# Expert bias folded into mean-shifted weights, x added where sums leave PSUM, gate weights' halves side by side, pieces re-placed

**Profiler page.** The page is one execution under the profiler, slowest core; times in us unless marked ns, Lnnn a source line. Parts: engine busy times, 40 slices in busy tenths (PEclk is TensorE's granted clock), DMA queues, the critical chain, the costliest instruction groups (busy, mean ns, idle before and its releaser), DMA issues.

```text
span 1660.8 us, 30190 instructions
## 1 busy us (share of the span) xinstructions
PE 1505.9 (91%) x10883; PEld 1249.6 (75%) x10883; DVE 1051.3 (63%) x2457; ACT 1140.0 (69%) x3298; POOL 1142.8 (69%) x1058
## 2 busy tenths in 40 slices
PE   4699998999988998999989999899998999989967
PEld 3587886778777887777867788678786788877854
DVE  4457565676756766476655866567675676646665
ACT  2589886786767767686766867678676776767630
POOL 1386779665796667955787666975679666786560
PEclk8799999999999999899999999999999999999987
DMA  5200100010100101001010010001010000100000
GB/s 168 65 16 13 41 27 15 9 34 22 35 15 6 38 21 33 15 15 41 10 33 13 24 35 19 24 14 34 22 35 14 8 25 20 33 16 27 8 7 13
DMA packets 80322, 44.05 MB, mean 27 GB/s; under 512 B 21826, under 2 KB 78508, under 8 KB 80046
## 3 DMA queue, kind: packets, MB, share of 16 engines
q1 hardware_dynamic: 79484, 41.83, 9.0%
q10 hardware_dynamic: 690, 0.29, 0.1%
HBM read 32.39 MB, written 9.18 MB: 25 GB/s over the span
## 4 chain that ended last, share of the span: by engine, by line
PE 58%; POOL 17%; DVE 11%; ACT 9%; issue 4%; DMA 1%; SPq 0%; POOLq 0%; DVEq 0%; ACTq 0%
PE o_ps L1314 15%; PE l_ps L1244 7%; PE s_ps L1228 6%; PE s_ps L1230 6%; POOL a_lo L599 6%; PE s_ps L1229 5%; ACT w_all L718 5%; PE aux L1228 5%; PE aux L1229 5%; PE aux L1230 5%; DVE a_all L907 2%; PE aux L1412 2%; ACT a_hi L741 2%; POOL ra L584 2%; DVE v_all L894 2%
## 5 line engine op out<-in xcount | busy, mean ns | idle before, releaser
L599 POOL TENSOR_TENSOR a_lo<-a_all,a_hi 128x512 fp32r<-128x512 f32 (+2 forms) x640 | 711.0, 1125 | 383.2 <-ACT a_hi L741 382.6
L907 DVE TENSOR_TENSOR a_all<-s_ps,w_all 128x512 f32<-128x512 f32 (+3 forms) x768 | 422.7, 554 | 498.4 <-PE s_ps L1230 484.0
L718 ACT ACTIVATE w_all<-l_ps,bias 128x128 f32<-128x128 f32 x2304 | 628.6, 386 | 61.5 <-PE l_ps L1244 60.8
L741 ACT ACTIVATE a_hi<-a_all 128x512 fp32r<-128x512 f32 (+2 forms) x640 | 365.5, 591 | 311.5 <-DVE a_all L907 309.1
L1314 PE MATMUL o_ps<-a_hi,v_all 128*128 128x512 f32 (+2 forms) x1280 | 476.5, 377 | 48.6 <-POOL a_lo L599 48.4
L1314 PEld LDWEIGHTS o_ps<-a_hi,v_all 128*128 128x128 f32 x1280 | 245.2, 192 | 100.2 <-POOL a_lo L599 67.5
L1228 PE MATMUL s_ps<-q_hi,xt_hi 128*128 128x512 f32 (+3 forms) x768 | 289.7, 377 | 13.8 <-DVE a_all L907 13.6
L1230 PE MATMUL s_ps<-q_hi,xt_lo 128*128 128x512 f32 (+3 forms) x768 | 268.8, 350 | 0.0
L1229 PE MATMUL s_ps<-q_lo,xt_hi 128*128 128x512 f32 (+3 forms) x768 | 268.6, 350 | 0.0
L1314 PE MATMUL o_ps<-a_lo,v_all 128*128 128x512 f32 (+2 forms) x640 | 233.8, 365 | 0.0
L1228 PEld LDWEIGHTS s_ps<-q_hi,xt_hi 128*128 128x128 f32 x768 | 147.2, 192 | 31.7 <-issue 12.7
(11 more groups left out here) (172 smaller groups left out, 2364.7 us busy)
## 6 DMA issues: line engine op xcount, KB each, us to landing
mt<-m_scratch SPq DMA_DIRECT2D x62, 128.0 KB, 2.0
nt<-n_scratch SPq DMA_DIRECT2D x62, 128.0 KB, 2.6
tx<-in_L_attn_x SPq DMA_DIRECT2D x9, 512.0 KB, 4.3
out<-yn SPq DMA_DIRECT2D x16, 256.0 KB, 2.2
yx<-in_L_attn_x SPq DMA_DIRECT2D x7, 512.0 KB, 4.2
ea<-ea_scratch SPq DMA_DIRECT2D x126, 16.0 KB, 1.9
eb<-eb_scratch SPq DMA_DIRECT2D x126, 6.0 KB, 1.8
ea_scratch<-tx SPq DMA_DIRECT2D x15, 128.0 KB
```

Of the source, the lines that this page charges most:

```text
L599: pool.tensor_tensor(a_lo[r][:, 0:t1 - t0], a[r][:, 0:t1 - t0], a_hi[r][:, 0:t1 - t0].bitcast(F32), ALU.subtract).then_inc(a_lo_done, 1)
L718: last = act.activation(w[k][:, W_AT[j] + dd, :].rearrange("p (f c) -> p f c", f=2), l_ps[:, :, slot * HF:(slot + 1) * HF], ACT.Exp, bias= ...
L741: act.activation(a_hi[r][:, 0:t1 - t0], a[r][:, 0:t1 - t0], ACT.Copy).then_inc(a_hi_done, 1)
L907: dve.tensor_tensor(a[(n * NG + g) % NA][:, 0:t1 - t0], s_ps[:, g % 2, 0:t1 - t0], w[n % 2][:, at:at + (t1 - t0) // P, :].rearrange("p i n ...
```

**Old kernel.**

| what | value |
|---|---|
| median of 3 runs | 1660.3 us (1659.88 to 1661.54) |
| the profiled execution | 1662.63 us, its span 1660.8 us |
| TensorE matmul busy | 1505.9 us, 91% of the span |
| ScalarE busy | 1140.0 us, 69% |
| GpSimd busy | 1142.8 us, 69% |
| VectorE busy | 1051.3 us, 63% |
| chain that ended last | PE 58%, POOL 17%, DVE 11%, ACT 9%, issue 4% |
| mean granted TensorE clock | 0.961 of full speed |
| matmuls | 10883 |

**Reference program.**

```python
x = x + attention(layernorm(x), ...)
x = x + experts(layernorm(x), ...)

# attention, 8 heads
q, k, v = x @ Wq.T, x @ Wk.T, x @ Wv.T          # per head, 128 wide
g   = -softplus(x @ Wg.T + bg);  G = cumsum(g)
lam = softplus(x @ Wdl.T + Lparam)              # 12 levels per head
A   = (q @ k.T) * scale * exp(G_t - G_s) * lam[t, level(t - s)]   # s <= t
out = (A @ v) @ Wo.T + x
return layernorm(out) * ln_g + ln_b

# experts, 8 of them, the best two count
gate = softmax(x @ Wg + bg);  keep and renormalize the top 2
y    = einsum('bsi,eoi->bseo', x, We) + be
return einsum('bseo,bse->bso', y, gate_sparse)
```

**Patch.**

- Expert bias: each expert piece was four matmuls, the first of which put the bias into PSUM (a tile of ones against a tile of bias rows). It is now three. The normed rows x2 are raised by one (their shift becomes `mean * rs + 1`), and to each expert's weights the same number is added along the input, `(be - sum of weights) / 128`, so that the product with the raised rows brings the bias. The gate's bias row has the column sums of the gate weights subtracted.
- x in the attention output: the sums begin with the matmul of the "lo" part alone, and the "hi" part is added on VectorE in the instruction that takes the sums out of PSUM (a copy becomes an addition).
- Gate logits: per tile of 128 tokens, three matmuls of 8 columns become one of 16 and one of 8, and VectorE adds the halves in one more operation.
- Banks of the pieces: `_until` begins at -1000 and -999. The start-up pieces all had the first bank; they now alternate.
- A dozen table entries (V, Y, T, H, z, gate, up, dev1) move by a few places; the start-up gets weight-shifting operations on VectorE, an early Exp on ScalarE, and other small loads.

```diff
-_count, _until = [0, 0], [-2, -1]
+_count, _until = [0, 0], [-1000, -999]
...
-                    dve.tensor_copy(yt[:, cols], o_ps[:, cols]).then_inc(y_done, 1)
+                    dve.tensor_tensor(yt[:, cols], o_ps[:, cols], xt_hi[b % 2][:, cols].bitcast(F32), ALU.add).then_inc(y_done, 1)
...
-                    for part, src in enumerate((xt_hi, xt_lo)):
-                        pe.matmul(o, identr[:, :], src[b % 2][:, f * HALF:(f + 1) * HALF], start=(part == 0),
-                                  stop=True, skip_group_check=True)
+                    pe.matmul(o, identr[:, :], xt_lo[b % 2][:, f * HALF:(f + 1) * HALF], start=True, stop=True,
+                              skip_group_check=True)
...
-                        last = three(o[:, i * E:(i + 1) * E], x2t_hi[:, tok], x2t_lo[:, tok], fwg_hi[:, :], fwg_lo[:, :])
+                        both = o[:, 2 * i * E:(2 * i + 2) * E]
+                        pe.matmul(both, x2t_hi[:, tok], fwg2[:, :], start=True, stop=True, skip_group_check=True)
+                        last = pe.matmul(both[:, 0:E], x2t_lo[:, tok], fwg2[:, 0:E], start=False, stop=True,
+                                         skip_group_check=True)
...
-                    pe.matmul(o, onesr[:, :], be2[:, cols], start=True, stop=False)
-                    three(o, x2t_hi[:, tok], x2t_lo[:, tok], wet_hi[:, cols], wet_lo[:, cols],
-                          start=False).then_inc(aux_full, 1)
+                    three(o, x2t_hi[:, tok], x2t_lo[:, tok], wet_hi[:, cols], wet_lo[:, cols]).then_inc(aux_full, 1)
...
                 def second_deviation(b, part):
                     deviation(b, part, e_ve2, e_rs2, e["ve2"], e["rs2"])
-                    shift(part, e_mv2, e_rs2, e_sh2, e["sh2"])
+                    tiles = tiles_of(part)
+                    pool.tensor_tensor(e_sh2[:, tiles], e_mv2[:, 0, tiles], e_rs2[:, tiles], ALU.mult).then_inc(e["ms2"], parts(part))
+                    pool.wait_ge(e["ms2"], upto(b, part))
+                    pool.tensor_scalar(e_sh2[:, tiles], e_sh2[:, tiles], 1.0, None, ALU.add).then_inc(e["sh2"], parts(part))
...
+                dve.wait_ge(s_we, 16)
+                dve.tensor_reduce(wsum, we_v, AX, ALU.add).then_inc(s_wes, 1)
+                dve.wait_ge(s_wes, 1)
+                dve.scalar_tensor_tensor(shift_e, wsum, -1.0, be_t, ALU.mult, ALU.add).then_inc(s_wes, 1)
+                dve.wait_ge(s_wes, 2)
+                dve.scalar_tensor_tensor(we_v, shift_e[:, :, None].broadcast_to([P, E, P]), 1.0 / D, we_v, ALU.mult,
+                                         ALU.add).then_inc(s_wes, 1)
```

More of the change, by code:

```diff
@@ L37 @@
 NLOG = LV * H + H
-BE = 33
-BEK = P
 SCALE = 1.0 / np.sqrt(np.float32(P))
@@ L136, in program @@
         wet_lo = sb("wet_lo", [P, E * P], F32R)
[L137 to L141, removed]
+        fwg2 = sb("fwg2", [P, 2 * E], F32R)
         wcat_hi = sb("wcat_hi", [P, NLOG], F32R)
@@ L152, in program @@
                    m_dram, n_dram, ea_dram, eb_dram, cst, mask, m, c, negm, identb, identr, rows,
-                   wet_hi, wet_lo, fwg_hi, fwg_lo, be2, onesr, wcat_hi, wcat_lo)
+                   wet_hi, wet_lo, fwg2, wcat_hi, wcat_lo)
 MEAN_VAR = 6
@@ L170 @@
 NE_ROWS = NLV * H
-NGATE = 17
+NGATE = 18
 CHAIN_TILE = 6
@@ L175 @@
 Q_AT = {6: 0, 20: 1}
-V_AT = {10: 0, 26: 1, 36: 2, 42: 3}
+V_AT = {11: 0, 26: 1, 36: 2, 46: 3}
 Q_OUT = {11: 0, 21: 1}
-V_HIGH = {9: 0, 28: 1, 39: 2, 45: 3}
-V_LOW = {17: 0, 32: 1, 41: 2, 49: 3}
+V_HIGH = {9: 0, 28: 1, 37: 2, 45: 3}
+V_LOW = {18: 0, 32: 1, 41: 2, 49: 3}
 EXPAND_A, EXPAND_B = 10, 21
-PE_MORE = {6: [('Y', 0)], 22: [('Y', 1)], 100: [('T', 0)], 118: [('Z', 0)], 120: [('T', 1)], 122: [('X', 0)],
+PE_MORE = {12: [('Y', 0)], 21: [('Y', 1)], 92: [('T', 0)], 118: [('Z', 0)], 120: [('T', 1)], 122: [('X', 0)],
            130: [('Z', 1), ('X', 1)], 142: [('L', 0)], 182: [('G', 0)], 202: [('EL', 0)], 214: [('EL', 1)],
[3 rows of a table removed]
[3 rows of a table added]
 DVE_MORE = {5: [('t_stat', 0), ('t_stat', 1)], 13: [('t_stat', 2), ('t_stat', 3)], 17: [('o', 1), ('stat1', 0)],
@@ L190 @@
             81: [('stat2', 0)], 88: [('stat2', 3)], 89: [('stat2', 1)], 93: [('stat2', 2)], 97: [('mean2', 0)],
-            109: [('t_low', 0)], 121: [('z', 0)], 125: [('t_low', 1)], 129: [('x_low', 0)], 137: [('x_low', 1)],
-            140: [('z', 1)], 145: [('gate', 0)], 152: [('gate', 1)], 161: [('gate', 2)], 169: [('gate', 3)],
+            101: [('t_low', 0)], 121: [('z', 0)], 125: [('t_low', 1)], 129: [('x_low', 0)], 133: [('z', 1)],
+            137: [('x_low', 1)], 145: [('gate', 0)], 152: [('gate', 1)], 169: [('gate', 2), ('gate', 3)],
             173: [('softplus', 0), ('softplus', 1)], 177: [('guard', 0)], 185: [('sums', 0)], 189: [('decay', 0)],
             193: [('log', 0)], 197: [('log', 1)], 205: [('l_low', 0)], 221: [('up', 0)],
[3 rows of a table removed]
[3 rows of a table added]
             381: [('o', 0)]}
-ACT_MORE = {16: [('y', 0)], 24: [('y', 1)], 100: [('t_high', 0)], 120: [('t_high', 1)], 121: [('x_high', 0)],
+ACT_MORE = {13: [('y', 0)], 24: [('y', 1)], 92: [('t_high', 0)], 120: [('t_high', 1)], 124: [('x_high', 0)],
             128: [('x_high', 1)], 136: [('abs', 0)], 140: [('num', 0)], 156: [('exp', 0)], 162: [('ln', 0)],
             186: [('lnl', 0)], 204: [('l_high', 0)], 220: [('l_high', 1)]}
[L202 to L206, removed]
+POOL_MORE = {32: [('dev1', 0)], 37: [('xb', 0)], 41: [('t_dev', 0)], 44: [('xb', 1)],
+             48: [('apply1', 0), ('apply1', 1)], 49: [('scale', 0)], 52: [('apply1', 2), ('apply1', 3)],
+             56: [('add', 0)], 60: [('scale', 1)], 61: [('add', 1)], 69: [('t_apply', 0)], 73: [('t_apply', 1)],
+             77: [('t_apply', 2)], 81: [('t_apply', 3)], 93: [('dev2', 0)], 96: [('apply2', 0)], 97: [('apply2', 1)],
+             101: [('apply2', 2)], 104: [('apply2', 3)], 273: [('total', 0)], 369: [('total', 1)]}
 TOKEN_PIECES = ("T", "Z", "G", "EL")
@@ L254, in main_stage @@
                m_dram, n_dram, ea_dram, eb_dram, cst, mask, m, c, negm, identb, identr, rows,
-               wet_hi, wet_lo, fwg_hi, fwg_lo, be2, onesr, wcat_hi, wcat_lo):
+               wet_hi, wet_lo, fwg2, wcat_hi, wcat_lo):
     with ExitStack() as ctx:
@@ L288, in main_stage @@
         onesq = sb("onesq", [P, P])
-        mhalf = sb("mhalf", [P, NC])
+        mhalf, mhalf_exp = sb("mhalf", [P, NC]), sb("mhalf_exp", [P, NC])
         tx = sb("tx", [P, NC, P])
@@ L321, in main_stage @@
         wot = a_all[:, 0:WD]
-        ones, neg = first_use(4 * WD, P), first_use(4 * WD + P, P)
+        ones, neg, minus = (first_use(at, P) for at in (4 * WD, 4 * WD + P, 3 * WD))
         wcr_t, fwg = first_use(4 * WD + 2 * P, NLOG), first_use(4 * WD + 2 * P + NLOG, E)
         W1 = NT * P
-        wv, we, be_rows = (first_use(W1 + i * WD, WD) for i in range(3))
+        wv, we = (first_use(W1 + i * WD, WD) for i in range(2))
+        be_t, wsum, shift_e = (first_use(W1 + 2 * WD + i * E, E) for i in range(3))
+        be8 = first_use(W1 + 2 * WD + 4 * E, P, E)
+        we_v = we.rearrange("p (e c) -> p e c", e=E)
         wcr = first_use(W1 + 4 * WD, P, NLOG)
@@ L338, in main_stage @@
         mask_in, n_in = sem("mask_in"), sem("n_in")
-        s_qk, s_vo, s_small, s_we, s_cst, s_ones = (sem(n) for n in ("s_qk", "s_vo", "s_small", "s_we", "s_cst", "s_ones"))
-        s_lw, s_row = sem("s_lw"), sem("s_row")
+        s_qk, s_vo, s_we, s_cst, s_ones = (sem(n) for n in ("s_qk", "s_vo", "s_we", "s_cst", "s_ones"))
+        s_lw, s_row, s_exp = sem("s_lw"), sem("s_row"), sem("s_exp")
         s_consts, s_m, s_wot, s_wotc, s_n, s_wet = (sem(n) for n in ("s_consts", "s_m", "s_wot", "s_wotc", "s_n", "s_wet"))
         s_hi, s_lo, s_mst, s_nst = (sem(n) for n in ("s_hi", "s_lo", "s_mst", "s_nst"))
-        s_cat, s_rows, s_fwg, s_be, s_ones_r, s_wetc = (sem(n) for n in ("s_cat", "s_rows", "s_fwg", "s_be", "s_ones_r",
-                                                                           "s_wetc"))
+        s_cat, s_rows, s_fwg, s_wes, s_wetc = (sem(n) for n in ("s_cat", "s_rows", "s_fwg", "s_wes", "s_wetc"))
         e_in, m_in = ([sem(f"{n}{k}") for k in range(2)] for n in ("e_in", "m_in"))
@@ L352, in main_stage @@
                                         "el_lo stored").split()}
-        e = {k: sem(f"e_{k}") for k in ("x_in xb st1 mv1 ve1 rs1 r0 r1 x1 st2 mv2 ve2 rs2 sh2 x20 x21 hi gate gexp gates "
+        e = {k: sem(f"e_{k}") for k in ("x_in xb st1 mv1 ve1 rs1 r0 r1 x1 st2 mv2 ve2 rs2 ms2 sh2 x20 x21 hi gate gexp gates "
                                         "chain total").split()}
@@ L606, in deviation @@
                     pool.wait_ge(s_rs, upto(b, part))
-                def shift(part, mv, rs, sh, s_sh):
-                    tiles = tiles_of(part)
-                    pool.tensor_tensor(sh[:, tiles], mv[:, 0, tiles], rs[:, tiles], ALU.mult).then_inc(s_sh, parts(part))
                 def token_deviation(b):
                     deviation(b, None, t_ve, t_rs, t["ve"], t["rs"])
```

(70 more changed lines are left out.)

**Outcome.** Faster: a run takes 3.2% less time than it did.

The changed kernel took 1608.42 us, as the median of 4 runs (1608.09 to 1609.23), and the kernel before 1660.15 us beside it. The ratio is 0.9684, with a 95% interval of 0.9672 to 0.9696: 51.7 us faster. Forecast were 1621 us, in a range of 1611 to 1634.

The account below looks back on a forecast made before the run. TensorE was taken to set the pace in heads with expert pieces, GpSimd in heads 0 and 1. Bias 27, gate 4, residual 1, end part 3 + 1.5 and start-up 3 sum to 39.5 us: 1621 us, range 1611 to 1634.

Parts of the forecast that it names:

- the end part: End of the kernel, clock at half speed for a while: 3 us for 16 pieces' bias matmuls, 1.5 us for gate logits.
- that of the start-up: Start-up pieces wait for one bank: alternating banks returns 4 us, less about 1 us for new loads and weight shifting.
- the bias term: Heads with expert pieces, seven sequences: 112 bias matmuls go, 27 to 35 us of TensorE, 27 us counted.
- the moved pieces meet full banks: Strongest way to end slower: splits not ready, idle time exceeds the matmuls removed, 1666 us; slower by over 0.2%, chance 0.02.
- The windows behind that step: Of 48 us each: heads 0 and 1 with GpSimd busy 46.56 us, heads 6 and 7 with TensorE busy 48.00 us.
- The residual: Head 0, where TensorE isn't the limit: two matmuls fewer in each of eight sequences, 1 us counted of some 4 us.
- the gate's price: Gate logits inside the heads: eight short matmuls dropped per sequence, estimated at 0.1 us each, 4 us in all.

Follow-up runs that it names:

- the kernel that took 1642.3 us: Kernel before with dev1 at place 32, the value pieces moved and the entries of heads 1 to 3 moved as well: 1642.30 us, ratio 0.9889.

**Why the prediction was wrong.**

The direction was right, the sum 12 us short. One term was missing, those of the bias and the end part were too large, and that of the start-up too small.

**The main cause of the surplus is the order of the pieces, which the forecast counted as nothing.** With the new place tables alone the kernel before took 1646.7 us instead of 1661.7, 15 us less; the changed kernel with the old tables took 1628.9 us instead of 1608.4. The rest of the change is then worth 33 us (the ratio of 0.9798) to 37 us (51.7 less 14.9), near the 39.5 us that the forecast gave to all. That this is near is in part luck, since inside it the bias term was too high and that of the start-up too low. The step that failed was the one that let the moved pieces in only as a risk ("the moved pieces meet full banks") and priced no gain.

The swap of the tables, made both ways, shows that the order is the cause. By which path it pays is read from traces cut at the same point of each head and summed over sequences two to seven (48 heads); only one of its entries, in the second point below, was changed alone.

| new tables against old, us | heads 0 and 1 | heads 2 and 3 | heads 4 to 7 | sum |
|---|---|---|---|---|
| shorter, kernel before | 5.6 | 14.2 | -4.3 | 15.5 |
| shorter, changed kernel | 12.4 | 10.0 | -5.4 | 17.0 |
| less lost to the clock, kernel before | 7.5 | 9.9 | 0.0 | 17.4 |
| less lost to the clock, changed kernel | 10.0 | -3.5 | 0.0 | 6.5 |

- *The clock.* The time lost to it is length times one less granted clock. Before, each of these sequences had one or two stretches at half speed in head 1, behind waits of about 1.1 and 1.8 us for GpSimd, and another from the end of head 2. With the new tables on the kernel before, the loss in heads 2 and 3, where GpSimd isn't full, went from 11.5 to 1.6 us. But the changed kernel with the old tables has none there, and 3.5 us with the new ones. Before, the falls at the end of head 2 came within 1.5 us of the last of the gate's 24 matmuls of 8 columns, with no wait just ahead; the change makes them 16, and neither of the two traces with 16 has such a fall. So the gate's part of the change is as good a reason for the clock in these heads as the order, and no run changed it alone. What is lost in head 1 costs less, since GpSimd is busy there for 29.3 of 29.6 us: it took 29.6 us at a clock of 0.83, and 29.9 us at 0.94.
- *VectorE behind GpSimd.* In head 0 norm operations of 0.16 us took 1.26 and 0.77 us while GpSimd's a_lo (the "lo" part of the product) was made, and TensorE waited 1.70 us for the product behind them. With one GpSimd entry moved they took 0.16 us, a wait of 0.45 us was left of the 1.70 us, head 0 was 1.0 us shorter and the kernel 3.9 us faster. In the changed kernel with old tables the same wait is 2.79 us. Over the whole of that kernel TensorE waits 23.8 us for VectorE's product, and 2.5 us with the new tables, so this is the path that changed most there; that the one entry is worth more in it wasn't measured. The Trainium skill, "SBUF — State Buffer", section "Who interferes with whom", says that a VectorE instruction with two SBUF inputs contends with a GpSimd instruction that reads SBUF, and that the order of issue decides which of two is blocked. The trace agrees: the operation of 1.26 us has two SBUF inputs, began 0.05 us behind an a_lo of 1.29 us and ended 0.02 us behind its end.

**The bias matmuls were put too high.** The forecast was that TensorE sets the pace in the heads with expert pieces, so 112 matmuls come off at 0.24 us, 27 us, and 3 us more at the end. The distance itself was about right: 0.23 or 0.24 us to the follower for 72 of the 112, 0.30 to 0.34 us for the rest. With that matmul left out alone the kernel took 1642.4 us, 19.3 us less. In heads 4 to 7 a matmul gave 0.18 us, for waits grew in its place (in the fourth sequence 0.19 us for VectorE in head 4, and from 0.54 to 1.00 us for GpSimd in head 6). Of the 17.2 us that those heads gave over six sequences, the others took back 2.9, while the loss to the clock in them grew by 3.0.

**The windows behind that step were placed wrongly.** The stretch of 453 to 501 us was read as heads 0 and 1 and that of 597 to 645 us as heads 6 and 7. Cut at a fixed point of each head, the first holds head 1 and parts of its neighbours, and the second head 7 with parts of head 6 and of head 0 of the next sequence. GpSimd is the limit in head 1 alone (29.33 of 29.55 us); in head 0 it is busy 16.16 of 21.61 us. And in heads 5 and 6 TensorE had 0.66 and 0.54 us of idle time, where the forecast had none.

**The residual.** From heads 0 and 1 being read as one, with GpSimd full, it followed that two matmuls fewer per sequence in head 0 (those that added the "hi" part of x) would give 1 us in all. Between the kernel with the tables alone and the whole change head 0 went from 20.2 to 19.8 us, about the 0.46 us that the two take: 3.5 us over eight sequences. With the old tables, though, heads 0 and 1 together grew by 4.0 us over six sequences when the other changes came in. Both comparisons hold the rest of the change too, so the price stays open.

**The start-up.** Forecast were 4 us for alternating the two PSUM banks of the pieces, less 1 us for the additions. The bank rule alone gave 6.5 us, and the trace has the cut behind the start-up 8.2 us earlier with it and 5.7 us in the changed kernel. Sign and reason held, the term was half of what it measured. Forecast from two waits of 1.41 and 1.51 us, it left out that other pieces wait for the one bank as well.

**The end part and the gate.** Behind the last value matmul (the last one that adds to the output sums) 2.7 us were gained, where 4.5 were forecast. The gate's matmuls take 3.2 us there instead of 4.9, near the 1.5 us that had been put down; leaving out the bias matmul alone shortened that part by about 1.8 us, not 3. Inside the heads the gate's price wasn't measured alone, its effect on the clock included.

**What to carry to other kernels.**

Before a window is read for "who sets the pace", cut the trace at a fixed point of each unit of work; round numbers of microseconds mix units with different limits. Give a changed order a term of its own, and look for it in two places that the trace before already shows: the waits of TensorE behind short operations of VectorE that take many times their usual length beside GpSimd, and the stretches below full clock, with what TensorE did ahead of each (waits, or a block of very narrow matmuls). Here a stretch of low clock cost nothing that could be seen in the head where GpSimd was full. Equal sums of clock and time over a whole kernel don't show a cause unless they agree head by head too. And what was removed from a stream busy for nearly all of its time came back at about three quarters, 0.18 of 0.24 us.

**What the runs showed of the hardware.**

The granted clock halved where TensorE had no wait over 2 us. Two windows of 5 us of the kernel before, in head 1 of the fourth sequence:

```profile
666.14:671.14 5.00, 4.26 (x16) 3.30 (x15) 0.47 (x2) 2.53 (x8) 5.00 (x4) 0.53 0.00 0
671.14:676.14 5.00, 4.76 (x15) 3.62 (x16) 1.97 (x5) 2.83 (x10) 5.00 (x5) 0.50 0.00 0
```

Ahead of the first of them TensorE had waited for GpSimd twice, 1.09 us to 660.64 and 1.87 us to 664.84, and a third wait of 0.52 us fell into it. The Trainium skill, "TensorE: Matmul & The Clock Gate", section "What's actually happening", has two levels, 1.2 and 2.4 GHz. The trace agrees: the granted clock of these two windows is 0.53 and 0.50 of full speed, and that of undisturbed ones 1.00.

It also halved without a wait just ahead. At the end of head 2 of the same sequence stand the gate's 24 matmuls, each with 8 columns. Here are the first and the last of them, and a matmul of 512 columns behind the fall of the clock, which came at 707.36 us:

```profile
704.34 0.17 PE L1228 MATMUL aux<-fwg_hi,x2t_hi 128*128 128x8 f32 x1
...
706.83 0.25 PE L1230 MATMUL aux<-fwg_hi,x2t_lo 128*128 128x8 f32 x1
...
707.59 0.63 PE L1230 MATMUL s_ps<-q_hi,xt_lo 128*128 128x512 f32 x1
```

TensorE's last wait over 0.1 us had ended at 697.13 us. The same matmul took 0.39 us in this head at full clock. In the eight traces with 24 of these matmuls such a fall stands within 1.5 us of the last of them in 29 of 48 sequences (all six before the change, none in the kernel that took 1642.3 us), and in the two traces with 16 in none of 12. So the narrow matmuls alone don't bring it about; what else must come together isn't shown.

VectorE operations with one input in SBUF can be held up too. In the changed kernel with the old tables, tensor_scalar operations on 8 columns took 1.23 and 0.96 us, until GpSimd's instruction was done, and 0.17 us elsewhere; they began 0.08 and 0.06 us behind the start of that instruction. In the sequences of the kernel before only those with two SBUF inputs were long. The tensor_scalar ones between them began 0.03 and 0.01 us ahead of GpSimd's and kept their 0.17 and 0.16 us: here the one that began behind the start of GpSimd's instruction was held.
